# The first value product of a decoder layer's self-attention, computed one place earlier on TensorE and copied one place earlier on ScalarE

## The chip, the cores and the metric

The kernel runs on the 8 cores of one Trainium2 chip. Each core runs the same program on its own data; there is no traffic between the cores. The metric is the device time in microseconds of the slowest core. Five engines of a core work side by side, each through its own list of instructions in order: TensorE (PE in the profile, with its weight loads as PEld), VectorE (DVE), ScalarE (ACT), GpSimd (POOL) and SyncE (SP), which here only issues transfers. They meet by semaphores that the kernel places by hand.

## The reference

One decoder layer on x of shape (4, 256, 128): causal self-attention with 8 heads of width 128 and rotary embedding, cross-attention with 16 heads over a context of (4, 512, 128), then a causal attention with 16 heads and a mixture of 8 experts, with a layer norm after each. The part that the change touches is the first attention:

```python
q = jnp.einsum('bim,mhd->bhid', x, wq)
k = jnp.einsum('bim,mhd->bhid', x, wk)
v = jnp.einsum('bim,mhd->bhid', x, wv)
q = rope(q)
k = rope(k)
s = jnp.einsum('bhid,bhjd->bhij', q, k) / jnp.asarray(D_HEAD, q.dtype)
...
p = jax.nn.softmax(s, axis=-1)
o = jnp.einsum('bhij,bhjd->bhid', p, v)
return jnp.einsum('bhid,hdm->bim', o, wo)
```

## The kernel before, in words

A core has one batch entry and the rows of one half of the sequence; it needs keys and values of all 256 positions (two tiles of 128). Everything up to the experts is in fp32, some of it split into high and low parts. The weights of values and output are multiplied into one: `value_output_weights(g)` makes wv*wo for four heads (group g) in PSUM bank 7 (`WV`), ACT's `wvo_copy(g)` brings it to `wvo`, `head_values(g, t)` multiplies the tokens of tile t by it (one 128x512 product into the same bank 7), and `value_copy(g, t)` on ACT brings that to `v_sb`. So there are four such products, (0, 0), (0, 1), (1, 0) and (1, 1), and each must wait until bank 7 has been copied out.

All engines run a loop over k, written out in program order, in which the heads are pipelined. For head u the steps are:

- `head_rows(u)` on PE (L483): projections of queries and keys into PSUM
- rotation on DVE (L999, L1004), then the sum of its two halves on POOL (L1225, semaphore `a_sum`)
- `head_scores(u)` on PE (L463, L464), waits for `a_sum`
- maximum on DVE (L988), `head_exp(u)` on ACT (L833), reciprocal (L1013) and scaling (L1018, semaphore `a_prob`) on DVE
- transposes of the probabilities on PE (L507) at k = u + 3, their copy on ACT (L848)
- product with the values on PE (L517) at k = u + 4, which sums all heads into one bank; it needs both value copies of its group

Between these, the PE makes the keys and values of the cross-attention (`kv_tile(j)`, three fp32r products, L110 to L112), which ACT copies out (`kv_out(j)`, L802 and L804) or DVE and POOL take over. `high_xw(c)` on ACT (L794) and L1234 on POOL split the weights for it as they come in by DMA, in 4 pieces (L377). After the last head, DVE adds the residual and takes the statistics of the layer norm, POOL takes the power (L269) and then finishes the sums of the rotated keys (L1203, L1205), on which the scores of the cross-attention (L576) wait.

At k = 3 the PE's order is: transposes of head 0, `head_values(0, 0)`, `kv_tile(0)`, `head_scores(2)`, `head_values(0, 1)`, `kv_tile(1)`. ACT's is: `head_exp(1)`, copy of head 0's transposes, `value_copy(0, 0)`, `kv_out(0)`, `value_copy(0, 1)`, `kv_out(1)`.

Of the kernel before, what the change touches and what calls it, by code (L numbers as in the profile page):

```python
# [75 lines left out]
def wait(eng, sem, n):  # L76

    if n > 0:
        eng.wait_ge(sem, n)
# [13 lines left out]
def build(nc, ctx, a, out):  # L93
# [11 lines left out]
    def bank(i):  # L105
        return PS[:, i, :]
# [252 lines left out]
    def xw_step(k):  # L359
        return {3: 1, 4: 2, 6: 3}.get(k)  # L360

    with nc.Block() as block:
# [52 lines left out]
        def _(pe):  # L415
# [10 lines left out]
            def kv_tile(j):  # L426

                pe.wait_ge(c_lo, 1)
                ws = kv_columns(j)
                pe.wait_ge(x_wlo, XW_CHUNKS.index(ws.start // 512 * 512) + 1)  # L430
                earlier = [i for i in range(j) if KV_BANK[i] == KV_BANK[j]]
                if earlier:
                    drained(earlier[-1])
                elif KV_BANK[j] == WV:
                    pe.wait_ge(a_vsb, 4)
                elif KV_BANK[j] in (QK, QK + 1):
                    pe.wait_ge(a_rot, AH - 1 + KV_BANK[j] - QK)
                if j in KV_RING:
                    pe.wait_ge(x_qT, 2)
                if KV[j][0] == "key":  # L440
                    mm3(pe, bank(KV_BANK[j]), xw_hi[:, ws], xw_lo[:, ws], cT_hi[:], cT_lo[:]).then_inc(x_kv, 1)
                else:
                    t = slice(KV[j][2] * P, KV[j][2] * P + P)
                    mm3(pe, bank(KV_BANK[j]), cT_hi[:, t], cT_lo[:, t], xw_hi[:, ws], xw_lo[:, ws]).then_inc(x_kv, 1)

            def value_output_weights(g):

                pe.wait_ge(in_wvo[g], 16)
                wait(pe, a_vsb, 2 * g)
                for j in range(4):  # L450
                    last = pe.matmul(PS[:, WV, j * P:(j + 1) * P], awvo[:, g, 0, j, :], awvo[:, g, 1, j, :],
                                     start=True, stop=True)
                last.then_inc(a_W, 1)
# [3 lines left out]
            def head_scores(u):  # L457

                pe.wait_ge(a_sum, u + 1)
                wait(pe, a_prob, 2 * u - 2)  # L460
                s = PS[:, SB + u % 2, 0:3 * P]
                q, kk = rot[:, u % 2, 0, 0:S], rot[:, u % 2, 0, S:2 * S]
                pe.matmul(s[:, 0:S], q[:, 0:P], kk, start=True, stop=False, skip_group_check=True)  # L463
                pe.matmul(s[:, S:3 * P], q[:, P:S], kk[:, P:S], start=False, stop=True,  # L464
                          skip_group_check=True).then_inc(a_S, 1)

            def head_values(g, t):

                pe.wait_ge(a_wv, g + 1)
                wait(pe, a_vsb, 2 * g + t)  # L470
                ts = slice(t * P, (t + 1) * P)
                pe.matmul(bank(WV), xT[:, ts], wvo[:], start=True, stop=True).then_inc(a_V, 1)  # L472

            def head_rows(u):

                pe.wait_ge(in_xT, 16)
                pe.wait_ge(in_aw[u if u < 2 else u // 2 + 1], 16)
                earlier = [v for v in range(u) if ROWS_BANK[v] == ROWS_BANK[u]]
                if earlier:
                    pe.wait_ge(a_rot, earlier[-1] + 1)  # L480
                for j in range(2):
                    ws = slice(u * 256 + j * P, u * 256 + j * P + P)
                    last = pe.matmul(PS[:, ROWS_BANK[u], j * S:(j + 1) * S], aw[:, ws], xT[:], start=True, stop=True)  # L483
                last.then_inc(a_qk, 1)
# [11 lines left out]
            for k in range(1, AH + 4):  # L496
                if k == 1:
                    head_scores(0)
                    value_output_weights(0)
                if k in ROWS:  # L500
                    head_rows(ROWS[k])
                u = k - 3
                if 0 <= u < AH:
                    pe.wait_ge(a_prob, 2 * u + 2)
                    wait(pe, a_pT, u)
                    for j in range(3):
                        last = pe.transpose(PS[:, PT, j * P:(j + 1) * P],  # L507
                                            prob[:, u % 2, j * P:(j + 1) * P], ident)
                    last.then_inc(a_PT, 1)
                u = k - 4  # L510
                if 0 <= u < AH:
                    pe.wait_ge(a_pT, u + 1)
                    pe.wait_ge(a_rot, 3)
                    pe.wait_ge(a_vsb, 2 * (u // 4) + 2)
                    hs = slice(u * D, (u + 1) * D)
                    for j, (i, t) in enumerate(((0, 0), (0, 1), (1, 1))):
                        last = pe.matmul(PS[:, YB, i * D:(i + 1) * D], pT[:, u % 2, j * P:(j + 1) * P],  # L517
                                         v_sb[:, t, hs], start=(u == 0 and j == 0),
                                         stop=(u == AH - 1 and j > 0), skip_group_check=True)
                    last.then_inc(a_PV, 1)  # L520
                if k in (3, 6, 7):
                    head_values(k // 6, k % 6 % 3)
                if k in KV_MID:
                    kv_tile(KV_MID[k])
                u = k - 1
                if 1 <= u < AH:
                    head_scores(u)
                if k == 2:
                    head_rows(4)
                if k == 3:  # L530
                    head_values(0, 1)
                if k == 4:
                    value_output_weights(1)
                if k in KV_END:
                    kv_tile(KV_END[k])
# [246 lines left out]
        def _(act):  # L782
# [8 lines left out]
            def high_xw(c):  # L791
                cs = slice(XW_CHUNKS[c], XW_CHUNKS[c] + 512)
                act.wait_ge(in_xw[XW_CHUNKS[c] // 512], 16)
                act.copy(xw_hi[:, cs], xw[:, cs]).then_inc(x_whi, 1)  # L794

            def kv_out(j):
                kind, n, st = KV[j]
                if j in KV_DVE:
                    return
                act.wait_ge(x_kv, j + 1)  # L800
                if kind == "key":
                    act.copy(kT[:, n, st, :], bank(KV_BANK[j])).then_inc(x_kvout, 1)  # L802
                else:
                    act.copy(xv[:, st, 8 * n:8 * n + 8, :, :],  # L804
                             bank(KV_BANK[j]).rearrange("p (h a d) -> p h a d", h=8, a=2)).then_inc(x_kvout, 1)
# [4 lines left out]
            def wvo_copy(g):  # L810
                act.wait_ge(a_W, g + 1)
                act.copy(wvo[:], bank(WV)).then_inc(a_wv, 1)

            def value_copy(g, t):
                act.wait_ge(a_V, 2 * g + t + 1)
                act.copy(v_sb[:, t, g * 512:(g + 1) * 512], bank(WV)).then_inc(a_vsb, 1)
# [12 lines left out]
            def head_exp(u):  # L829
                act.wait_ge(a_max, u + 1)  # L830
                for i in range(2):
                    cols = slice(S * i, S + P * i)
                    act.activation(PS[:, SB + u % 2, cols], PS[:, SB + u % 2, cols], ACT.Exp,  # L833
                                   bias=nmax[:, u % 2, i:i + 1], scale=-1.0,
                                   accum_out=den[:, u % 2, i:i + 1])\
                       .then_inc(a_exp, 1)

            head_exp(0)
            high_xw(0)
            for k in range(2, AH + 3):  # L840
                u = k - 2
                if 1 <= u < AH:
                    head_exp(u)
                u = k - 3
                if 0 <= u < AH:
                    act.wait_ge(a_PT, u + 1)
                    wait(act, a_PV, u - 1)
                    act.copy(pT[:, u % 2, :], PS[:, PT, 0:3 * P]).then_inc(a_pT, 1)  # L848
                if k == 4:
                    wvo_copy(1)  # L850
                if k in (3, 6, 7):
                    value_copy(k // 6, k % 6 % 3)
                if k == 2:
                    wvo_copy(0)
                if k in KV_MID:
                    kv_out(KV_MID[k])
                if k == 3:
                    value_copy(0, 1)
                if k in KV_END:
                    kv_out(KV_END[k])  # L860
                if xw_step(k) is not None:
                    high_xw(xw_step(k))
# [533 lines left out]
```

## Time and profile before

| | us |
|---|---|
| median of 3 runs | 137.12 (137.08 to 152.33) |
| the profiled execution | 137.19 |
| its span on the slowest core, core 1 | 135.4 |
| spans of the 8 cores | 134.3 to 135.4 |
| mean granted TensorE clock of the 8 cores | 0.993 to 1.000 |

The profile is of one execution on its slowest core. The span runs from the first to the last instruction; the execution's own time is 1.8 us longer. Times within the span are counted from its start. A matmul in fp32 is recorded in more than one pass, so that one product gives two rows of the trace. Starts and ends of matmuls overlap by the depth of the array: in the timeline the next one starts before the end of the one ahead, in the chain of waits each piece counts only from there on.

### The profile page before, as it was taken

How to read it: one execution, taken by the hardware profiler on the slowest of the kernel's cores; microseconds unless marked ns; L12 is line 12 of the kernel's file. 1: busy time of each engine (PE TensorE's matmuls, PEld its weight loads, DVE VectorE, ACT ScalarE, POOL GpSimd, SP SyncE). 2: the span in 40 equal slices, each digit the busy share in tenths (PEclk: the TensorE clock that was granted, in tenths of full speed). 3: DMA queues.
4: the chain of work that ended last, by engine and by line, in shares of the span. 5: the costliest groups of instructions: out<-in, count | busy, mean ns of one | idle time of the engine just before them, and what ended most of it. 6: DMA issues, size and time to landing. Idle time of an engine off the chain costs nothing.

```text
span 135.4 us, 3088 instructions; the slowest of 8 cores (134.3 to 135.4 us)
## 1 busy us (share of the span) xinstructions
PE 125.4 (93%) x1152; PEld 89.8 (66%) x1152; DVE 88.5 (65%) x229; ACT 69.9 (52%) x173; POOL 79.4 (59%) x86
## 2 busy tenths in 40 slices
PE   6999699999999998999999999989889999999980
PEld 2377468997788667567757756645655665699970
DVE  0349999989797746427868867664289872376331
ACT  3042768674873628553452550500398975377640
POOL 3305955999999798899699699934303421020001
PEclk9999999999999999999999999999999999999997
DMA  4999999920000699950000000000000000000000
GB/s 111 170 240 293 304 281 333 293 79 0 2 2 5 192 236 300 315 207 0 5 0 5 0 5 0 0 5 0 0 2 0 0 5 0 0 7 0 0 0 19
DMA packets 5342, 11.56 MB, mean 85 GB/s; under 512 B 848, under 2 KB 2256, under 8 KB 5328
## 3 DMA queue, kind: packets, MB, share of 16 engines
q1 hardware_dynamic: 4896, 10.85, 27.2%
q10 hardware_dynamic: 432, 0.52, 1.7%
q8 instruction: 9, 0.15, 0.5%
q14 instruction: 5, 0.04, 0.1%
HBM read 11.31 MB, written 0.07 MB: 84 GB/s over the span
## 4 chain that ended last, share of the span: by engine, by line
PE 62%; DVE 13%; issue 12%; POOL 8%; ACT 3%; POOLq 0%; DVEq 0%; ACTq 0%
PE PS L576 7%; PE PS L117 7%; PE PS L619 7%; PE PS L483 5%; PE PS L517 4%; DVE xrd L1045 4%; PE PS L691 4%; PE PS L632 3%; POOL kT L1205 3%; POOL kT L1203 3%; PE PS L472 3%; PE PS L463 2%; PE PS L507 2%; ACT f_hi L911 2%; PE PS L702 2%
## 5 line engine op out<-in xcount | busy, mean ns | idle before, releaser
L890 ACT ACTIVATE arena_x<-PS 128x1024 f32<-128x1024 f32 x16 | 15.5, 1023 | 16.7 <-PE PS L576 16.7
L1041 DVE TENSOR_SCALAR arena_x<-arena_x 128x1024 f32<-128x1024 f32 x16 | 15.3, 977 | 10.6 <-ACT arena_x L890 10.6
L117 PE MATMUL PS<-idle 128*128 128x512 bf16 x51 | 15.9, 448 | 1.3 <-POOL idle L1208 1.3
L576 PE MATMUL PS<-qS,kT 32*128 32x256 f32 x256 | 16.1, 387 | 0.7 <-POOL kT L1205 0.3
L619 PE MATMUL PS<-arena_x,xv 128*32 128x256 f32 x256 | 15.4, 381 | 0.4 <-DVE arena_x L1041 0.4
L576 PEld LDWEIGHTS PS<-qS,kT 32*128 32x128 f32 x256 | 12.6, 184 | 4.2 <-issue 3.1
L1225 POOL TENSOR_TENSOR arena_a<-arena_a 128x512 f32<-128x512 f32 x8 | 10.2, 1280 | 6.7 <-DVE arena_a L1004 6.7
L619 PEld LDWEIGHTS PS<-arena_x,xv 128*32 128x32 f32 x256 | 8.0, 110 | 6.6 <-DVE arena_x L1041 1.2
L958 ACT ACTIVATE k_t<-PS,arena_a 128x128 f32<-128x128 f32 x32 | 9.1, 368 | 5.2 <-PE PS L763 5.2
L1258 POOL TENSOR_TENSOR xs_b<-arena_x 128x512 f32<-128x512 f32 x6 | 9.7, 1629 | 3.5 <-DVE arena_x L1041 3.5
L1258 POOL TENSOR_TENSOR xs<-arena_x 128x512 f32<-128x512 f32 x8 | 11.3, 1434 | 0.6 <-DVE arena_x L1041 0.6
L1004 DVE TENSOR_TENSOR arena_a<-PS,arena_a 64x512 f32<-64x512 f32 x16 | 11.0, 688 | 0.2
L117 PEld LDWEIGHTS PS<-idle 128*128 128x128 bf16 x51 | 5.7, 113 | 7.8 <-issue 3.9
L1045 DVE RECIPROCAL xrd<-PS 128x256 f32<-128x256 f32 x4 | 7.0, 1758 | 4.3 <-PE PS L591 1.8
L763 PE MATMUL PS<-nT,arena_a 128*128 128x128 f32 x64 | 8.6, 278 | 0.0
L1289 POOL TENSOR_TENSOR frc<-fden,minus 128x4 f32<-128x4 f32 x3 | 3.0, 1010 | 9.1 <-ACT arena_x L920 9.1
L776 PE MATMUL PS<-arena_a,k_t 128*128 128x128 f32 x64 | 8.3, 275 | 0.0
L483 PE MATMUL PS<-xT,arena_a 128*128 128x256 f32 x32 | 8.1, 381 | 0.1
L244 POOL TENSOR_TENSOR lno_r<-lno_mv,half 128x1 f32<-128x1 f32 x1 | 0.5, 548 | 12.9 <-DVE lno_mv L234 12.9
L763 PEld LDWEIGHTS PS<-nT,arena_a 128*128 128x128 f32 x64 | 7.8, 192 | 0.4 <-ACT nT L952 0.4
L920 ACT ACTIVATE arena_x<-PS,fmx 128x256 f32<-128x256 f32 x16 | 7.5, 487 | 0.5 <-DVE fmx L1090 0.4
L776 PEld LDWEIGHTS PS<-arena_a,k_t 128*128 128x128 f32 x64 | 7.7, 192 | 0.0
(174 smaller groups left out, 286.3 us busy)
## 6 DMA issues: line engine op xcount, KB each, us to landing
arena_a<-in_experts SPq DMA_DIRECT2D x8, 514.0 KB, 9.7
arena_a<-in_pack SPq DMA_DIRECT2D x2, 512.0 KB, 9.5
arena_x<-in_pack SPq DMA_DIRECT2D x4, 256.0 KB, 11.2
arena_a<-in_pack SPq DMA_DIRECT2D x3, 256.0 KB, 9.2
xwq<-in_pack SPq DMA_DIRECT2D x1, 512.0 KB, 11.9
x_wo<-in_pack SPq DMA_DIRECT2D x1, 512.0 KB, 12.7
f_wqk<-in_pack SPq DMA_DIRECT2D x1, 512.0 KB, 13.0
fc_b<-in_fc_b SPq DMA_DIRECT2D x1, 512.0 KB, 13.5
```

The source lines that it names most:

```text
L117: pe.matmul(o, idle[:, 0:P], idle[:], start=True, stop=True)
L483: last = pe.matmul(PS[:, ROWS_BANK[u], j * S:(j + 1) * S], aw[:, ws], xT[:], start=True, stop=True)
L576: last = pe.matmul(PS[:, SB + i, c * S:(c + 1) * S], kT[r, n, part, ks], qS[r, n % 2, part * S:(part + 1) * S], start=(part == 0), stop=(p ...
L619: last = pe.matmul(PS[32 * i:32 * i + 32, out_bank(n), part * S:(part + 1) * S], xv[:, 2 * j + c, 4 * n + i, part, :], xp[:, s % 2, i, c, ...
L763: last = pe.matmul(PS[:, HB + k % 2, f * P:(f + 1) * P], experts[:, k, W1 + f * P:W1 + (f + 1) * P], nT[:], start=True, stop=True)
L776: last = pe.matmul(PS[:, EB[e % 3], 0:D], hT[:, e % 2, f, :], experts[:, e, W2 + f * D:W2 + (f + 1) * D], start=(f == 0), stop=(f == FT - 1))
L890: act.activation(xp[:, s % 2, 2 * m:2 * m + 2, :, :].rearrange("p i c n -> p (i c n)"), PS[:, SB + 2 * m:SB + 2 * m + 2, :].rearrange("p a ...
L1004: last = dve.tensor_tensor(rot[to, u % 2, 1, :].rearrange(both, w=2), raw[fr, :].rearrange(both, w=2), a_rope[fr, 1, :].unsqueeze(1).to_br ...
L1041: dve.tensor_scalar(p, p, CLIP_LO, CLIP_HI, ALU.max, ALU.min).then_inc(x_clip, 1)
L1045: dve.reciprocal(xrd[:], PS[:, QB, 0:S]).then_inc(x_rd, 1)
L1225: pool.tensor_tensor(rot[:, k % 2, 0, :], rot[:, k % 2, 0, :], rot[:, k % 2, 1, :], ALU.add)\
L1258: pool.tensor_tensor(to, xp[:, s % 2, hs, 0, :], xp[:, s % 2, hs, 1, :], ALU.add).then_inc(x_s2, 1)
```

## The change

On the PE, `head_values(0, 0)` moves from behind the transposes of head 0 to ahead of them. On ACT, `value_copy(0, 0)` moves from behind the copy of these transposes to ahead of head 1's exponentials, out of the loop. `wvo_copy(0)` is written ahead of the loop too, where it runs at the same place as before. The other three value products and their copies stay.

```diff
@@ TensorE @@
                 if k in ROWS:
                     head_rows(ROWS[k])
+                if k == 3:
+                    head_values(0, 0)
                 u = k - 3
                 if 0 <= u < AH:
                     pe.wait_ge(a_prob, 2 * u + 2)
...
                     last.then_inc(a_PV, 1)
-                if k in (3, 6, 7):
-                    head_values(k // 6, k % 6 % 3)
+                if k in (6, 7):
+                    head_values(1, k - 6)
                 if k in KV_MID:
                     kv_tile(KV_MID[k])
@@ ScalarE @@
             head_exp(0)
             high_xw(0)
+            wvo_copy(0)
+            value_copy(0, 0)
             for k in range(2, AH + 3):
...
                 if k == 4:
                     wvo_copy(1)
-                if k in (3, 6, 7):
-                    value_copy(k // 6, k % 6 % 3)
-                if k == 2:
-                    wvo_copy(0)
+                if k in (6, 7):
+                    value_copy(1, k - 6)
```

The PE's instructions around the transposes of head 0, before and after in one piece. PS is PSUM, const holds the identity for the transposes, wvo and xT are the operands of the value product; L509 is L507 with its line number after the change:

```order
 L464 MATMUL PS<-arena_a 128x128
 L483 MATMUL PS<-xT,arena_a 128x256 x2
-L507 MATMUL PS<-const,arena_a 128x128 x3
 L472 MATMUL PS<-wvo,xT 128x512
+L509 MATMUL PS<-const,arena_a 128x128 x3
 L110 MATMUL PS<-cT_hi,xw_hi 128x512
 L111 MATMUL PS<-cT_lo,xw_hi 128x512
```

The value product stands between head 4's projections and the three transposes now, and kv tile 0 follows the transposes directly.

ACT from the second part of head 0's exponentials on, before. v_sb is the values' tile, arena_a of L848 the transposed probabilities, kT the keys of kv tile 0:

```order
L833 ACTIVATE PS,den<-PS,nmax 128x128
L794 CAST xw_hi<-arena_x 128x512
L812 COPY wvo<-PS 128x512
L833 ACTIVATE PS,den<-PS,nmax 128x256
L833 ACTIVATE PS,den<-PS,nmax 128x128
L848 COPY arena_a<-PS 128x384
L816 COPY v_sb<-PS 128x512
L802 COPY kT<-PS 128x512
```

And ACT after the change, with the semaphores that each waits for (the lines are two to four further on):

```order
L835 ACTIVATE PS,den<-PS,nmax 128x128
L796 CAST xw_hi<-arena_x 128x512 [waits in_xw0]
L814 COPY wvo<-PS 128x512 [waits a_W]
L818 COPY v_sb<-PS 128x512 [waits a_V]
L835 ACTIVATE PS,den<-PS,nmax 128x256 [waits a_max]
L835 ACTIVATE PS,den<-PS,nmax 128x128
L852 COPY arena_a<-PS 128x384 [waits a_PT]
L804 COPY kT<-PS 128x512 [waits x_kv]
```

The copy of the values, which waits for the value product, has moved in front of the two exponentials of head 1.

## Rows read from the trace of the kernel before

**Rows 1.** The page: busy time of the PE, and the chain's shares by engine.

```profile
PE 125.4 (93%) x1152; PEld 89.8 (66%) x1152; DVE 88.5 (65%) x229; ACT 69.9 (52%) x173; POOL 79.4 (59%) x86
...
PE 62%; DVE 13%; issue 12%; POOL 8%; ACT 3%; POOLq 0%; DVEq 0%; ACTq 0%
```

**Rows 2.** Stretches: length, busy PE, PEld, DVE, ACT, POOL; clock, DMA share, GB/s.

```profile
17.00:30.00 13.00, 12.97 (x75) 10.89 (x76) 12.00 (x36) 9.31 (x29) 9.79 (x9) 1.00 0.81 255
30.00:44.00 14.00, 14.00 (x85) 11.39 (x85) 11.70 (x37) 8.55 (x25) 13.71 (x12) 1.00 0.01 2
```

**Rows 3.** The chain that ended last, in order of time: start, length, what.

```profile
17.57 0.86 PE PS L472 x2
...
52.95 2.01 PE PS L576 x32
```

**Rows 4.** Timeline of the PE, 14 to 20 us: start, length, instruction, [idle before, releaser].

```profile
14.40 0.70 PE L463 MATMUL PS<-arena_a 128*128 128x256 f32 x2 [0.30 <-POOL arena_a L1225]
14.94 0.38 PE L464 MATMUL PS<-arena_a 128*128 128x128 f32 x2
15.16 1.03 PE L483 MATMUL PS<-xT,arena_a 128*128 128x256 f32 x4
17.03 0.55 PE L507 MATMUL PS<-const,arena_a 128*128 128x128 f32 x3 [0.84 <-DVE arena_a L1018]
...
18.97 0.59 PE L463 MATMUL PS<-arena_a 128*128 128x256 f32 x2
19.40 0.38 PE L464 MATMUL PS<-arena_a 128*128 128x128 f32 x2
```

**Rows 5.** Timeline of ACT, 14 to 20 us.

```profile
14.89 0.61 ACT L794 CAST xw_hi<-arena_x 128x512 fp32r<-128x512 f32 x1
15.40 0.59 ACT L812 COPY wvo<-PS 128x512 f32<-128x512 f32 x1
17.65 0.45 ACT L833 ACTIVATE PS<-PS,nmax 128x256 f32<-128x256 f32 x1 [1.66 <-DVE nmax L988]
...
18.82 0.60 ACT L816 COPY v_sb<-PS 128x512 f32<-128x512 f32 x1
19.30 0.61 ACT L802 COPY kT<-PS 128x512 f32<-128x512 f32 x1
```

**Rows 6.** Timeline of the DVE, 19 to 28 us.

```profile
19.60 0.17 DVE L1013 RECIPROCAL rden<-den 128x2 f32<-128x2 f32 x1
...
21.75 1.39 DVE L1004 TENSOR_TENSOR arena_a<-PS,arena_a 64x512 f32<-64x512 f32 x2
23.34 0.17 DVE L1013 RECIPROCAL rden<-den 128x2 f32<-128x2 f32 x1 [0.21 <-ACT PS L833]
...
25.49 1.39 DVE L1004 TENSOR_TENSOR arena_a<-PS,arena_a 64x512 f32<-64x512 f32 x2
27.45 0.17 DVE L1013 RECIPROCAL rden<-den 128x2 f32<-128x2 f32 x1 [0.57 <-ACT PS L833]
```

**Rows 7.** Timeline of POOL: sums of heads 1 and 2, last rotation, layer norm.

```profile
13.07 1.27 POOL L1225 TENSOR_TENSOR arena_a<-arena_a 128x512 f32<-128x512 f32 x1 [0.85 <-DVE arena_a L1004]
...
16.81 1.28 POOL L1225 TENSOR_TENSOR arena_a<-arena_a 128x512 f32<-128x512 f32 x1
...
41.45 2.51 POOL L1194 TENSOR_TENSOR kT<-kT,x_cos 128x512 f32<-128x512 f32 x2
44.78 0.71 POOL L269 TENSOR_TENSOR ln_r<-ln_v,half 128x2 f32<-128x2 f32 x1 [0.82 <-DVE ln_v L264]
```

**Rows 8.** SP's first issue of an x_w piece, and line L377's landing times.

```profile
4.00 0.43 SPq L377 DMA_DIRECT2D arena_x<-in_pack  x1
...
DMA to landing us min/median/max: 8.6/11.2/12.7
```

**Rows 9.** Timeline of the PE on core 6, and on core 3.

```profile
16.22 0.55 PE L507 MATMUL PS<-const,arena_a 128*128 128x128 f32 x3 [0.83 <-DVE arena_a L1018]
...
16.52 0.55 PE L507 MATMUL PS<-const,arena_a 128*128 128x128 f32 x3 [1.34 <-DVE arena_a L1018]
```

## The prediction

> **What bounds the kernel now.** I read the page's busy shares and the shares of the chain first, then the chain in order of time, then the timeline of each engine between 12 and 53 us, which is where the edit lies. [rows 1] name the TensorE: busy for 93% of the span and 62% of the chain. The table of stretches [rows 2] says how hard: from 17 to 30 us the PE is busy for 12.97 of 13 us and from 30 to 44 us for 14.00 of 14, at a granted clock of 1.00, so in the loop over the heads each microsecond of PE work that goes, or is put into an idle piece, is worth its length as long as nobody else becomes late. One idle piece is left just ahead of that dense run: the transposes of head 0's probabilities start at 17.03 us after 0.84 us of idle time, released by the DVE that writes the probabilities [rows 4]. The PE's row before that wait, head 4's projections, ends at 16.19. The chain has the first value product right behind these transposes [rows 3].
>
> **The value product in the gap.** head_values(0, 0) is one 128x512 fp32 product, recorded as two passes; in the chain it holds the PE for 0.86 us [rows 3]. The edit takes those 0.86 us from behind the transposes and offers them to the 0.84 us in front of them. When can it start? In a flow the next instruction starts some 0.16 us before the modelled end of the one ahead (the scores' first part ends at 18.97 + 0.59 = 19.56, the next row starts at 19.40 [rows 4]), so the array is free at about 16.03. Its weights and its operand wvo need ACT's wvo copy, which ends at 15.40 + 0.59 = 15.99 [rows 5]; a release seems to take about 0.06 us (POOL's sum for head 1 ends at 14.34, the PE's scores start at 14.40 [rows 4, 7]), so 16.05. The product then lets the next instruction start at 16.91, or, if its weight load is not hidden, about 0.1 us later. The probabilities release the transposes at 17.03 either way. So they start between 0 and 0.1 us later than now, and 0.76 to 0.86 us of work have gone from behind them.
>
> **Who is late next.** Behind the transposes the PE now has kv tile 0 and then head_scores(2). These start at 18.97 now [rows 4], and would start at 18.11 with the product gone. But they wait for POOL's sum of head 2, which ends at 16.81 + 1.28 = 18.09 [rows 7] and does not move: POOL works back to back there. With the 0.06 us of release that is 18.15, a gain of 0.82 us and no longer 0.86. A scores start that comes out of a wait is also slower: from 14.40 to 14.94 is 0.54 us, from 18.97 to 19.40 is 0.43 us [rows 4], so 0.11 us are lost there. Gain: 0.82 - 0.11 = 0.71 us. If the transposes are 0.1 us late, the scores are not stalled but start at 18.21, a gain of 0.76. Bounds of this term: 0.71 and 0.86; I take 0.71, since the stalled row is the nearest one.
>
> The row of such a wait shows the weight load starting with the matmul at 14.40, not ahead of it. The Trainium skill (TensorE: Matmul & The Clock Gate, Part 2, the step on LDWEIGHTS) says that the PE pulls weight loads ahead of matmuls in flight, so that the next tile's weights load while the present one streams; if that held for the load that itself needs the awaited sum, the 0.11 us would not be lost and the sum would be 0.82 in place of 0.71.
>
> **The copy on ACT.** value_copy(0, 0) now stands in front of head_exp(1). wvo_copy(0) keeps its place; it is only written elsewhere. ACT is idle for 1.66 us in front of head 1's exponentials, until 17.65 [rows 5]. The product ends at 17.07 to 17.17, the copy starts then, and the next ACT instruction can follow 0.48 us behind the start of such a copy (18.82 to 19.30 [rows 5]): 17.55 to 17.68. So head 1's exponentials come at 17.65 or at most 0.05 us later. What is queued behind the waiting copy are these exponentials, and the DVE's reciprocal of head 1 waits for them; it runs at 19.60 without idle time, and the exponentials are through before 18.82, where ACT's next copies stand [rows 5, 6], so at least 0.78 us of cover hides the delay. Behind the exponentials ACT has the copy of the transposed probabilities and then kv tile 0's copy, which no longer has the value copy ahead of it: it can start at 18.82, where the value copy stands now, in place of 19.30 [rows 5], so kv tile 1, which reuses its bank and comes after the second value product, finds the bank free. head_values(0, 1) needs the value copy, now done by 17.8. Cost of the ACT part: nothing.
>
> **Does the rest of the loop pass 0.71 us on?** The DVE is the engine to fear. It is busy for 12.00 of the 13 us from 17 to 30 [rows 2], and its work up to the rotation of head 4, which ends at 21.75 + 1.39 = 23.14, does not depend on the moved time. But it then waits for ACT's exponentials, for 0.21 us at 23.34 and for 0.57 us at 27.45 [rows 6], and both times ACT had itself been waiting for the PE. Together 0.78 us: with everything on PE and ACT 0.71 us earlier, head 2's reciprocal gains only the first 0.2 us, and head 3's, for which the DVE is free at 25.49 + 1.39 - 0.20 = 26.68, runs at 27.45 - 0.71 = 26.74. From there the DVE goes with the PE. The PE does not feel the smaller shift in between: head 2's probabilities are ready at about 24.1, its transposes would start at 26.15 - 0.71. POOL is the second: it works without a break up to 41.45 + 2.51 = 43.96 and then idles for 0.82 us until the layer norm's statistics are there at 44.78 [rows 7]. Even if POOL gains nothing, those 0.82 us let the 0.71 through. Behind that stands POOL's serial run of sums up to the second scores at 52.95 [rows 3], which starts with that layer norm and so moves as a whole; from there on every step of the chain hangs on the one before. The experts' transfers are issued when the last head's output is done, 0.71 us earlier, into DMA engines with a share of 0.01 [rows 2], and nobody waits for them.
>
> **Sum.** The profiled execution took 137.19 us with a span of 135.4 (the slowest core), 1.8 us lying around the span. 135.4 - 0.71 = 134.7, or 136.48 for that execution; against the median of the runs, 137.12, it is 136.41. The gap is on all eight cores, between 0.83 us (core 6) and 1.34 us (core 3) [rows 9], so whichever core is slowest gains. Forecast: **136.4 us**, the mechanism's bounds 136.26 (0.86) and 136.41 (0.71), with a scatter between executions of up to 0.3% (0.4 us): 136.0 to 136.8 for this case alone. A measurement of this kernel tells about 2% from no change; this is 0.5%, so the verdict should be no change.
>
> **Rivals.**
> - **The DVE keeps the time.** If the waits of 0.21 and 0.57 us were not PE's doing through ACT, the DVE's own stream would set the loop and hand out nothing, or only part. For it speaks the DVE's 12.00 of 13 us; against it, that its waits are there and that later in the loop it waits again. Time: 136.8 to 137.1. Chance 0.13.
> - **A late transfer now holds the transposes (slower).** The wvo copy stands on ACT behind the cast of the first x_w piece, at 14.89 [rows 5]. Its DMA is issued at 4.00 and the transfers of this kind land 8.6 to 12.7 us after issue [rows 8], so between 12.6 and 16.7. If it lands later than 14.89, the value product and, new, the transposes behind it move by the same time. Before, the product had 17.41 - 16.05 = 1.36 us of slack there. The change is even when the cast is 0.71 us late (15.6) and loses 1.36 - 0.71 = 0.65 us when it is 1.36 us late: 137.8. Against it: no core shows a DMA wait at that cast. Chance 0.04.
> - **The clock falls.** The granted clock is 1.00 over 27 us without a gap [rows 2], which is the 2.4 GHz level, so closing one more gap of 0.84 us should not change it; if a denser PE lowered it somewhere, the loop's 27 us would be the first to grow, and 3% of them already gives 137.2. The Trainium skill (TensorE: Matmul & The Clock Gate, Part 1, the note on the peak-current limiter) says that a die goes down to 13/16 of its clock once three of its cores run dense matmuls; by that rule the loop would take 27 x 3/13 = 6.2 us more, an estimate from that page. By the rule, the trace does not agree, with the means of the eight cores at 0.993 to 1.000 in the table above. Chance 0.02.
> - **More than the product.** A gain over 0.9 us would need POOL's sum of head 2 to come earlier too; nothing of the edit does that. 136.0 or less: chance 0.04.
>
> **How the numbers follow.** The forecast's case has 0.77. The range takes in its own scatter and the DVE case up to no gain: 136.0 to 137.1. Faster by over 2% would be under 134.4 us, slower by over 2% over 139.9: 0.01 and 0.02, the latter for the clock.
>
> **What the changed profile would show.** The value product (first L472 row) at about 16.05, ahead of head 0's transposes; their idle time down from 0.84 to under 0.1; the scores of head 2 at 18.15 with a short wait for POOL; the value copy near 17.1 on ACT and head 1's exponentials still at 17.6 to 17.7; DVE's waits of 0.21 and 0.57 us down to about 0 and 0.1; POOL's idle time before the layer norm's power still there; the end of the loop's products 0.7 us earlier and the span at 134.7. It is wrong if the transposes start over 0.2 us later than now, if a new DVE or POOL wait turns up on the PE's rows between 17 and 43 us, or if the loop ends earlier and the sums behind it do not.

## The result and the profile after

| | before | after |
|---|---|---|
| median of the runs, us | 137.12 | 136.44 (136.32 to 136.61, 5 runs) |
| ratio, with its 95% interval | | 0.9952 (0.9937 to 0.9966) |
| profiled execution, us | 137.19 | 136.38 |
| its span on the slowest core, us | 135.4 (core 1) | 134.6 (core 0) |

The change takes 0.7 us, 0.5%. A difference under 2% counts as no change here, so that is the verdict; the interval of the ratio still excludes 1. Executions in which two or more of the cores ran at a lower granted clock (mostly 0.82 to 0.84; they occur with both kernels) are left out of all comparisons here.

The two profiles are of different cores, and each core enters the loop at its own time. So times are compared from a common mark: the scores of head 1, which on both cores start out of a wait for POOL (14.40 us before [rows 4], 14.33 after). All times after are 0.07 us earlier for that reason alone.

The PE's timeline after, over the stretch of [rows 4] (start, length, instruction, idle time before it and its releaser):

```profile
14.33 0.70 PE L463 MATMUL PS<-arena_a 128*128 128x256 f32 x2 [0.30 <-POOL arena_a L1227]
14.87 0.39 PE L464 MATMUL PS<-arena_a 128*128 128x128 f32 x2
...
15.97 1.12 PE L472 MATMUL PS<-wvo,xT 128*128 128x512 f32 x2
16.96 0.55 PE L509 MATMUL PS<-const,arena_a 128*128 128x128 f32 x3
...
17.58 0.39 PE L111 MATMUL PS<-cT_lo,xw_hi 128*128 128x512 f32 x1
17.81 0.39 PE L112 MATMUL PS<-cT_hi,xw_lo 128*128 128x512 f32 x1
18.07 0.70 PE L463 MATMUL PS<-arena_a 128*128 128x256 f32 x2
18.60 0.38 PE L464 MATMUL PS<-arena_a 128*128 128x128 f32 x2
```

The wait of 0.84 us before the transposes is gone, and the transposes start 2.63 us behind the mark, as before (17.03 - 14.40). The value product fills the gap: from its row to theirs it is 0.99 us. Of these the product itself needs 0.96, which is what it takes in run e4 below, where nothing else holds the next row; the last 0.03 are still a wait for the DVE. Head 2's scores start 3.74 us behind the mark in place of 4.57: 0.83 us earlier. But their first part takes 0.53 us to the next row, like the one at 14.33 (0.54), and not 0.43 as in [rows 4]. They waited for POOL, but their row shows no idle time, because the end that the profile models for kv tile 0 (17.81 + 0.39 = 18.20) reaches past their start. The weight loads, PE's second lane, show the wait:

```profile
15.97 0.30 PEld L472 LDWEIGHTS PS<-wvo,xT 128*128 128x128 f32 x2 [0.26 <-ACT wvo L814]
16.96 0.31 PEld L509 LDWEIGHTS PS<-const,arena_a 128*128 128x128 f32 x3 [0.69 <-DVE arena_a L1020]
...
18.07 0.30 PEld L463 LDWEIGHTS PS<-arena_a 128*128 128x128 f32 x2 [0.30 <-POOL arena_a L1227]
```

At each of the three waits the load starts with the release and not ahead of it, and the matmul starts with the load. Where nothing is waited for it is otherwise. This is the load for head 2's scores in the kernel before:

```profile
18.74 0.41 PEld L463 LDWEIGHTS PS<-arena_a 128*128 128x128 f32 x2
```

Its matmul starts at 18.97 [rows 4], 0.23 us behind it. The Trainium skill (TensorE: Matmul & The Clock Gate, Part 2) says that TensorE's queue can pull weight loads ahead of matmuls in flight. In this flow the trace agrees; at the three waits it does not show that, and the row of such a wait gave the right size. It is not only that the load's own data are missing: the value product loads its weights from xT (in the kernel the first operand of its matmul), which has been there since the first projections, and waits for the other operand, wvo. Its load starts with the release all the same.

ACT and the DVE after (timelines; [rows 5] and [rows 6] answer to them):

```profile
15.33 0.59 ACT L814 COPY wvo<-PS 128x512 f32<-128x512 f32 x1
17.14 0.58 ACT L818 COPY v_sb<-PS 128x512 f32<-128x512 f32 x1 [1.22 <-PE PS L472]
17.62 0.46 ACT L835 ACTIVATE PS<-PS,nmax 128x256 f32<-128x256 f32 x1
...
18.78 0.61 ACT L804 COPY kT<-PS 128x512 f32<-128x512 f32 x1
```

```profile
19.53 0.17 DVE L1015 RECIPROCAL rden<-den 128x2 f32<-128x2 f32 x1
...
23.09 0.17 DVE L1015 RECIPROCAL rden<-den 128x2 f32<-128x2 f32 x1
...
26.66 0.17 DVE L1015 RECIPROCAL rden<-den 128x2 f32<-128x2 f32 x1
```

Head 1's exponentials start at 17.62, 0.04 us later against the mark, and the reciprocal of head 1 does not notice. The DVE's waits of 0.21 and 0.57 us are both gone: head 3's reciprocal runs 12.33 us behind the mark in place of 13.05, 0.72 us earlier.

POOL after (answers to [rows 7]), and the first of the stretches (answers to [rows 2]):

```profile
16.74 1.28 POOL L1227 TENSOR_TENSOR arena_a<-arena_a 128x512 f32<-128x512 f32 x1
...
40.81 2.52 POOL L1196 TENSOR_TENSOR kT<-kT,x_cos 128x512 f32<-128x512 f32 x2
43.96 0.71 POOL L269 TENSOR_TENSOR ln_r<-ln_v,half 128x2 f32<-128x2 f32 x1 [0.64 <-DVE ln_v L264]
```

```profile
17.00:30.00 13.00, 13.00 (x79) 10.93 (x79) 12.69 (x37) 9.77 (x29) 10.43 (x9) 1.00 0.79 259
```

POOL's sum of head 2 ends at 18.02 and releases the scores 0.05 us later. Kv tile 0 alone would have let them start at 18.04 (17.81 and the 0.23 us that a pass of it takes), so this wait takes 0.03 us of the gain, and the slower start behind it 0.10. The DVE is now busy for 12.69 of the 13 us, where it was 12.00. The layer norm's power on POOL starts 29.63 us behind the mark; it was 44.78 - 14.40 = 30.38. So 0.75 us arrive at the end of the loop, and from there on the chain has the same steps as before and carries them on:

```profile
52.14 2.01 PE PS L578 x32
```

The second scores of the cross-attention were 38.55 us behind the mark [rows 3] and are now 37.81: 0.74. The span is 0.8 us shorter, of which 0.07 are the mark's.

### The profile page after: what moved, and what is told of

Its sections match the earlier page's. It is cut to its first block, busy times and chain, and to the rows that moved or that the text cites. A ratio compares the mean times of both kernels' runs of the same rounds, so it can differ in the third digit from the quotient of the medians.

```text
span 134.6 us, 3088 instructions; the slowest of 8 cores (133.6 to 134.6 us)
## 1 busy us (share of the span) xinstructions
PE 125.4 (93%) x1152; PEld 89.6 (67%) x1152; DVE 88.5 (66%) x229; ACT 69.8 (52%) x173; POOL 79.5 (59%) x86
## 4 chain that ended last, share of the span: by engine, by line
PE 62%; DVE 13%; issue 12%; POOL 9%; ACT 3%; POOLq 0%; DVEq 0%; ACTq 0%
PE PS L578 7%; PE PS L117 7%; PE PS L621 7%; PE PS L483 5%; PE PS L519 4%; DVE xrd L1047 4%; PE PS L693 4%; PE PS L634 3%; POOL kT L1207 3%; POOL kT L1205 3%; PE PS L472 3%; PE PS L463 3%; PE PS L509 2%; ACT f_hi L913 2%; PE PS L704 2%
```

## The experiments

In the traces I use the distance from the mark (start of head 1's scores) to the DVE's first addition of the residual, which is the end of the loop: 43.39 - 14.40 = 28.99 us before, 42.57 - 14.33 = 28.24 us after. It hardly depends on the core: in the profile before it is 28.99 to 29.09 us on the six cores whose scores of head 1 show such a wait, in the profile after 28.24 to 28.31 on the five. When a core enters the loop is left out by it; that differs between cores by over 1 us, and goes into the time of a run.

| run | what | time, us | ratio to before (95%) | mark to end of loop, us |
|---|---|---|---|---|
| before | | 137.12 | | 28.99 |
| after | | 136.44 | 0.9952 (0.9937 to 0.9966) | 28.24 |
| e1 | PE half alone | 137.19 | 1.0000 (0.9978 to 1.0021) | 29.02 |
| e2 | ACT half alone | 137.72, 137.74 | | 29.45 |
| e3 | before, wvo copy late | 137.24, 137.50 | | 29.27 |
| e4 | after, wvo copy late | 137.53, 138.51 | | 29.75 (core 1) |
| e5 | before, gap filled | 137.17 | 1.0003 (0.9986 to 1.0021) | 28.99 |
| e6 | after, more in the gap | 136.54 | 0.9970 (0.9952 to 0.9989) | 28.69 |
| e7 | after, last key sums later | 137.37 | 1.0032 (1.0013 to 1.0051) | 28.27 |
| e8 | after, lT first | 136.23 | 0.9934 (0.9913 to 0.9955) | 28.25 |
| e9 | after, again | 136.39 | 0.9946 (0.9931 to 0.9961) | 28.28 |
| e10 | e8, again | 136.17 to 136.23 | 0.9938 (0.9921 to 0.9954) | 28.26 (core 3) |

e2 to e4 have two times each and so no interval; what is said of them rests on the trace.

**e1, the PE half alone.** The edit of the PE stays, ACT is as before. Against the kernel after:

```diff
             high_xw(0)
-            wvo_copy(0)
-            value_copy(0, 0)
...
-                if k in (6, 7):
-                    value_copy(1, k - 6)
+                if k in (3, 6, 7):
+                    value_copy(k // 6, k % 6 % 3)
+                if k == 2:
+                    wvo_copy(0)
```

> The value product stands ahead of head 0's transposes, but its copy stays where it was on ACT, behind head 1's exponentials and the copy of the transposes. My theory is that the whole gain needs both halves: the copy then still starts at 18.82 and ends at 19.42, so the second value product, which reuses the bank, can't start before 19.45 (it starts at 19.62 in the kernel before), and of this 0.17 us a start out of a wait takes back 0.1. Gain about 0.1 us: 137.0. The rival, that the place on the PE alone brings the gain, expects 136.4, with the second value product at 18.9.

The PE's timeline, the second value product and the scores ahead of it, and the copy on ACT that it waits for:

```profile
18.16 0.70 PE L463 MATMUL PS<-arena_a 128*128 128x256 f32 x2
...
19.59 1.10 PE L472 MATMUL PS<-wvo,xT 128*128 128x512 f32 x2 [0.51 <-ACT v_sb L818]
...
18.84 0.60 ACT L818 COPY v_sb<-PS 128x512 f32<-128x512 f32 x1
```

No gain at all (29.02): the 0.8 us won in front of the scores turn into a wait for bank 7. The product that had 0.17 us to win starts at 19.59, later than the 19.45 I had put down: the copy ends at 19.44, nearly as expected, but the product follows it by 0.15 us and not by the 0.03 I had allowed. The start out of a wait takes the rest. So the gain of 0.1 us that I had expected is missing too, ACT's half is needed, and the rival falls.

**e2, the ACT half alone.** The PE is as before, ACT as after. Against the kernel after:

```diff
-                if k == 3:
-                    head_values(0, 0)
                 u = k - 3
...
-                if k in (6, 7):
-                    head_values(1, k - 6)
+                if k in (3, 6, 7):
+                    head_values(k // 6, k % 6 % 3)
```

> The copy stands ahead of head 1's exponentials, the value product stays behind head 0's transposes. My theory: the product ends at 18.43, its copy holds ACT until 18.94, so the exponentials start 1.3 us late (18.94 in place of 17.65), end at 19.86, and the DVE's reciprocal of head 1 comes at 19.9 in place of 19.60; kv tile 0's copy starts at about 20.1 in place of 19.30 and kv tile 1 waits for it for about 0.25 us. Loss 0.2 to 0.3 us: 137.3 to 137.4. The rival, that ACT has cover for this too, expects 137.1.

ACT's, the PE's and the DVE's rows in its trace:

```profile
18.49 0.59 ACT L816 COPY v_sb<-PS 128x512 f32<-128x512 f32 x1 [2.48 <-PE PS L472]
18.97 0.46 ACT L833 ACTIVATE PS<-PS,nmax 128x256 f32<-128x256 f32 x1
...
20.89 0.47 PE L110 MATMUL PS<-cT_hi,xw_hi 128*128 128x512 f32 x1 [0.23 <-ACT kT L802]
...
19.92 0.17 DVE L1013 RECIPROCAL rden<-den 128x2 f32<-128x2 f32 x1 [0.34 <-ACT PS L833]
```

The mechanism is the expected one, in each row, but the loss is 0.46 us (29.45) and not 0.2 to 0.3. The wait of kv tile 1 is shown as 0.23 us, which counts from the modelled end of the product ahead; in a flow the next row would start some 0.16 us before that end, as in [rows 4]. That makes 0.39 us. The first pass of the tile then takes 0.31 us to the next row (21.20) in place of 0.23, another 0.08, together 0.47. The rival, that ACT has cover for this too, falls, and so the PE's half is needed as well.

**e3 and e4, a late wvo copy.** This is the slower rival of the prediction, made by hand in both kernels: three copies on ACT between the cast and the wvo copy. They delay the wvo copy alone; a late transfer would delay the cast in front of it too.

```diff
             head_exp(0)
             high_xw(0)
+            for to in (kT[:, 3, 0, :], kT[:, 3, 1, :], k_t2[:, 0, :]):
+                act.copy(to, cT[:])
```

> The kernel before with three extra 128x512 copies on ACT, into buffers not in use yet, between the cast of the first x_w piece and the wvo copy; by the pitch of 0.51 us this makes the wvo copy 1.53 us late, as a late transfer would. The value product starts at about 17.6 in place of 17.41, head 1's exponentials still at 17.65: 0.2 to 0.3 us slower, 137.3 to 137.4.

> The changed kernel with the same three copies. The value product at about 17.6, and behind it head 0's transposes at about 18.5 in place of 17.03, kv tile 0, then the scores of head 2 at about 19.7 in place of 18.15. By the mechanism redone row by row, what the product displaces at a lateness of 1.53 us is only the three transposes: 0.4 to 0.5 us slower than the kernel before with the same copies, 137.8. By the price in the prediction (1.36 - 0.71) it would be 0.65 us slower than that kernel, 138.0. If transposes late by 1.5 us cost nothing, 136.5.

In e3 (slowest core, core 6; mark at 14.42) the PE's rows are:

```profile
17.05 0.55 PE L507 MATMUL PS<-const,arena_a 128*128 128x128 f32 x3 [0.85 <-DVE arena_a L1020]
17.62 1.12 PE L472 MATMUL PS<-wvo,xT 128*128 128x512 f32 x2
...
19.28 0.59 PE L463 MATMUL PS<-arena_a 128*128 128x256 f32 x2
```

In e4 on core 1 (mark at 14.24):

```profile
17.45 1.12 PE L472 MATMUL PS<-wvo,xT 128*128 128x512 f32 x2 [1.42 <-ACT wvo L814]
18.41 0.49 PE L509 MATMUL PS<-const,arena_a 128*128 128x128 f32 x3
...
19.44 0.59 PE L463 MATMUL PS<-arena_a 128*128 128x256 f32 x2
...
20.25 0.62 ACT L804 COPY kT<-PS 128x512 f32<-128x512 f32 x1
...
21.02 0.47 PE L110 MATMUL PS<-cT_hi,xw_hi 128*128 128x512 f32 x1
```

e3 came out as expected: its loop is 0.28 us longer than before. The product stands at the same distance from the mark in both (3.20 and 3.21 us). Head 2's scores come 4.86 and 5.20 us behind it, and the end of the loop 29.27 and 29.75: e4 is 0.48 us slower than e3. So the order of the change does lose if the wvo copy is late, with the sign of the rival, but by 0.48 us and not by the 0.65 of the prediction; the price redone for e4 had 0.4 to 0.5. Of these, 0.34 us are there at head 2's scores: the three transposes, which now can't run in the product's wait. The other 0.14 us come behind them. Kv tile 1 (L110) starts at 21.02, out of a wait for ACT's copy of kv tile 0, which ends at 20.87: the late product has delayed ACT's exponentials, and these the copy.

On core 7, the slowest of e4 (136.7 us), the PE was idle for longer, 1.97 us, and something else shows. First its timeline, then its stretches with the clock in the third column from the right:

```profile
16.66 1.18 PE L472 MATMUL PS<-wvo,xT 128*128 128x512 f32 x2 [1.97 <-ACT wvo L814]
...
18.71 0.63 PE L111 MATMUL PS<-cT_lo,xw_hi 128*128 128x512 f32 x1
```

```profile
16.00:17.60 1.60, 0.94 (x2) 0.44 (x3) 1.59 (x7) 0.61 (x2) 1.14 (x1) 1.00 0.88 294
17.60:21.00 3.40, 3.40 (x12) 2.89 (x11) 1.92 (x5) 2.36 (x7) 1.28 (x1) 0.50 1.02 321
21.00:25.00 4.00, 4.00 (x23) 3.19 (x22) 2.98 (x9) 2.88 (x8) 1.13 (x1) 1.00 0.97 311
```

From 17.6 to 21 us the granted clock is 0.50, which is the 1.2 GHz level, and a pass of a kv tile takes 0.63 us (L111 here) where it takes 0.39 in the profile after. The other seven cores waited 1.42 to 1.69 us at the same place and stayed at 1.00.

**e5 and e6, is the gap free, and is it full?** Three bf16 matmuls on a tile of zeros, whose result nobody uses, in front of head 0's transposes: in e5 in the kernel before, in e6 in the kernel after behind the moved product. In e5 the line `if k == 3` is new too.

```diff
                 if k == 3:
+                    keep_clock(pe, 3, bank(PT))
```

> The kernel before with three idle bf16 128x512 matmuls into an unused bank right ahead of head 0's transposes, 0.65 us of PE time. If the gap of 0.84 us is free for any work, nothing changes: transposes still released by the DVE, time 137.1. If work there costs its length, 137.8.

> The changed kernel with the same three idle matmuls behind the moved value product. My theory says that the gap is full and the PE now sets the loop: the transposes start 0.6 us later, the scores of head 2 no longer stall (0.1 us won back): 0.5 us slower than the changed kernel, 136.9 to 137.0. If there were still room, 136.4.

The PE's transposes in e5, whose mark is at 14.27:

```profile
16.90 0.55 PE L509 MATMUL PS<-const,arena_a 128*128 128x128 f32 x3 [0.20 <-DVE arena_a L1020]
```

And head 2's scores in e6, whose mark is at 13.90:

```profile
18.19 0.59 PE L463 MATMUL PS<-arena_a 128*128 128x256 f32 x2
```

In e5 the DVE still releases the transposes, 2.63 us behind the mark, and the loop is as long as before (28.99): work in the gap is free. In e6 the same work costs 0.45 us (28.69 against 28.24), near the expected 0.5. The scores start 4.29 us behind the mark, 0.55 later, and unstalled (0.59, not 0.70), which gives 0.1 back. The time did not come out as expected: 136.54 us and not 136.9 to 137.0. Against the kernel after that is a loss of 0.1 us by the times and of 0.25 by the ratios, with intervals that overlap. For the profiled execution the trace has the reason: the slowest core of e6 had its mark 0.43 us earlier than that of the kernel after (13.90, 14.33), and so both spans are 134.6. The trace is the firmer witness. The gap is full, and the PE sets the loop.

That has a price which the slowest cores do not show. On core 0 of e5 and on core 7 of e8 the projections ahead of the gap start after 0.42 and 0.35 us of idle time that no engine's work explains. There the transposes start 2.93 and 3.07 us behind the mark, and the loop ends at 29.23 and 28.64: 0.24 and 0.39 us later than on the slowest cores of the same runs. A full gap passes on a delay that the empty one of 0.84 us had room for.

**e7, who releases the second scores?** The last two key sums on POOL go behind the first additions of the cross-attention's loop:

```diff
-            pool.wait_ge(x_kprod, 4)
-            for which in range(2):
-                key_sums(3, which, k_t2)
...
+                if s == 0:
+                    pool.wait_ge(x_kprod, 4)
+                    for which in range(2):
+                        key_sums(3, which, k_t2)
```

> The changed kernel with POOL's last two key sums (for the last quarter of the heads) moved from in front of the cross-attention's loop to behind its first additions. The chain puts the PE's wait of 0.34 us before the second scores down to the last of these sums. The code only asks for the first quarter's sums and for the exponentials of the scores before, so one theory (A) says that ACT's exponentials, which end at the same time, release them: wait and time stay, 136.4. Theory B, that the sums do, as the prediction had it: the wait goes, 0.3 us faster, 136.1.

The PE's row of the second scores:

```profile
51.76 2.01 PE L578 MATMUL PS<-qS,kT 32*128 32x256 f32 x32 [0.34 <-issue]
```

The sums are gone from there and the wait of 0.34 us is still there. From the residual's addition to these scores it is 9.57 us, as in the kernel after (52.14 - 42.57). Theory B falls. What I had not seen is that the sums would hurt at their new place: the time is 137.37 us, 0.9 more. The trace shows it in two steps. The DVE clips the exponentials before the PE multiplies them with the values, and the two clips behind the second scores, beside which the moved sums now run, take 3.29 us; the product with the values waits. A little later the PE's denominators, the sums of the exponentials, wait for POOL. These are e7's rows, the last one is the two clips in the kernel after:

```profile
54.88 3.29 DVE L1043 TENSOR_SCALAR arena_x<-arena_x 128x1024 f32<-128x1024 f32 x2 [1.52 <-ACT arena_x L892]
...
58.23 1.93 PE L621 MATMUL PS<-arena_x,xv 128*32 128x256 f32 x32 [0.36 <-DVE arena_x L1043]
...
64.03 0.64 PE L593 MATMUL PS<-xs,ones 128*32 128x256 f32 x8 [0.87 <-POOL xs L1265]
...
55.26 1.61 DVE L1043 TENSOR_SCALAR arena_x<-arena_x 128x1024 f32<-128x1024 f32 x2 [2.01 <-ACT arena_x L892]
```

From the residual's addition the product is 0.42 us later than in the kernel after (16.04 in place of 15.62), the denominators 1.36 us (21.84 in place of 20.48). The slowest core of e7 had its mark 0.41 us earlier, which leaves the 1.0 us between the spans (135.6, 134.6); between the medians it is 0.93.

**e8, lT ahead of a kv copy on ACT.**

```diff
-            for j in KV_NORM:
+            for j in KV_NORM[:-1]:
                 kv_out(j)
...
                            scale=vec[:, V_LAT:V_LAT + 1]).then_inc(l_act, 1)
+            for j in KV_NORM[-1:]:
+                kv_out(j)
```

> The changed kernel with ACT's copy of the fourteenth kv tile moved from in front of the scaling of the layer norm's transposes (lT) to behind it. lT would start about 0.27 us earlier, the first query product follows; the second waits for that copy about 0.1 us. If the path layer norm, lT, queries, first scores, exponentials sets the time (theory A), 0.15 to 0.25 us faster than the changed kernel: 136.2. If POOL's sums set it (theory B), no change: 136.4.

ACT's exponentials, the PE's second scores and POOL's last sum, in its trace:

```profile
49.76 1.94 ACT L894 ACTIVATE arena_x<-PS 128x1024 f32<-128x1024 f32 x2 [1.74 <-PE PS L578]
...
51.80 2.01 PE L578 MATMUL PS<-qS,kT 32*128 32x256 f32 x32 [0.34 <-issue]
...
50.73 1.29 POOL L1209 TENSOR_TENSOR kT<-kT,k_t 128x512 f32<-128x512 f32 x1
```

The exponentials end at 51.70, the scores start at 51.80, and POOL's last sum ends only at 52.02. So the sums do not hold them; ACT does. From the residual's addition to the first scores it is 5.20 us in place of 5.46, to the second 9.30 in place of 9.57. Theory A holds. By its trace this kernel is 0.27 us ahead of the kernel after at the second scores; its time is 136.23 us, 0.66% less than before, with an interval that overlaps the other's.

**e9 and e10, both once more on one chip.**

> The changed kernel once more, beside the next one on the same chip. 136.4, and in the trace the layer norm's statistics 28.1 us behind the second scores' start (28.87 in the kernel before).

> The changed kernel with lT ahead of the copy of the fourteenth kv tile, as before: 0.25 us below the run beside it, 136.2; the first scores of the cross-attention 0.28 us earlier behind the same layer norm.

e9 repeats the result: 136.39 us and 28.28 us to the end of the loop. The 28.1 us of its expectation, from the second part of head 1's scores to the statistics, are 43.07 - 14.93 = 28.14 on its core 5. e10 has three times, 136.17, 136.19 and 136.23, against 136.18 to 136.50 of e9. The direction is that of e8, the step of 0.25 us between the two is not established by these times. The traces repeat it: from the residual's addition to the first scores it is 5.19 us on cores 0 to 3 of e10 and 5.45 to 5.48 us on the eight cores of e9.

## Why the prediction was right, and where it was not

- **The value product in the gap.** Right. The product starts 1.64 us behind the mark (1.65 was put down), needs 0.96 us (0.86 or 0.1 more was put down), and the transposes are released by the DVE as before, and not later. e5 shows that the gap is free, e6 that it is then full.
- **POOL's sum caps the gain, and the stalled start costs 0.11.** Right in both: the scores come 0.83 us earlier (0.82), their first part takes 0.10 us longer (0.11). 0.71 us was forecast, 0.75 arrived at the end of the loop and 0.68 in the medians.
- **The copy on ACT.** Right: the exponentials 0.04 us later, kv tile 0's copy earlier. That this half is needed, e1 shows: without it the gain is nil. That ACT's cover has an end, e2 shows: alone, this half loses 0.46 us. One size of the prediction does not hold everywhere: a release took the 0.06 us or so that it assumed at the waits of the changed kernel, but 0.15 us where ACT's copy frees a bank (e1, e2, e4).
- **The loop passes it on.** Right: DVE's two waits went, and POOL keeps 0.64 us of idle time before the layer norm. The rival of the DVE falls by that. But it is now busy for 12.69 of the 13 us, and its reciprocals of heads 2 and 3 follow its own work without idle time, so it stands next. That POOL works "without a break" up to the layer norm was too strong (9.79 us of 13 in [rows 2]); nothing hung on it.
- **"POOL's serial run of sums up to the second scores".** Wrong, and without effect on the sum. I took the chain's word for the releaser. Two things end at the same time there, as the timelines of POOL and ACT of the kernel after show:

```profile
50.81 1.28 POOL L1207 TENSOR_TENSOR kT<-kT,k_t 128x512 f32<-128x512 f32 x1
...
50.10 1.94 ACT L892 ACTIVATE arena_x<-PS 128x1024 f32<-128x1024 f32 x2 [1.78 <-PE PS L578]
```

  The sum ends at 52.09, the exponentials at 52.04, the scores start at 52.14, and the code does not ask for that sum. e7 and e8 show that the release is ACT's, whose path also starts with the layer norm; that is why the gain came through all the same. Here the prediction had luck: a path of ACT's that began elsewhere would have kept the gain back.
- **The slower rival's price.** Its sign is shown by e4 against e3; its size was wrong. I subtracted the gain of 0.71 us from the slack of 1.36, two numbers that do not belong together. By rows: kv tile 0 starts behind the product before (at 17.41 or later), behind product and transposes after. At a lateness L of the product that is max(17.41, 16.05 + L) + 0.86 against max(17.03, 16.91 + L) + 0.38, so the two are even at L of about 0.98 and the loss ends at 0.38, to which the waits on ACT add. Measured at L = 1.55 (3.20 - 1.65): 0.34 us at head 2's scores, 0.48 at the end of the loop.
- **The clock.** Nothing of the kind in the profiled execution of the kernel after: its stretches stand at 1.00 up to the last matmul, and the means of its eight cores at 0.993 to 1.000, as before. e4's core 7 shows a fall on the other side, after the PE had been idle, not when it was denser.

## What to carry to other kernels

An idle piece of the bounding engine was worth the work that fitted into it, less what the next wait behind it took: look for that next releaser (here POOL's sum, which ends 0.05 us before the scores start) before adding up durations, and count a start out of a wait (0.08 to 0.11 us here). A step that is moved on one engine must take its copy on the other engine with it, or the buffer hands the time back. Where the chain names a releaser and another engine ends within 0.1 us of it, read the code's waits before building on the name.

## What the runs showed of the hardware

- On a full PE a wait costs more than its row shows: 0.23 us shown in e2, 0.46 us lost.
- A weight load behind a wait did not start before the release, even where only the other operand (0.26 us, the value product after) was waited for; in a flow the load for head 2's scores stood 0.23 us ahead of its matmul.
- From the end of ACT's copy out of a PSUM bank to the start of the matmul that reuses the bank it was 0.15 us (e1 19.44 to 19.59, e2 20.74 to 20.89, e4 20.87 to 21.02). From the end of the wvo copy to the product that reads wvo it was 0.05 us (15.92 to 15.97, after).
- In e4 the granted clock of one core, behind an idle PE of 1.97 us, stood at 0.50 from 17.6 to 21.0 us; the other seven, with 1.42 to 1.69 us, stayed at 1.00.
- The DVE's clip of 128x1024 in SBUF takes 0.69 us alone. In e7 a clip that began while POOL's addition ran took 1.67 us:

```profile
51.54 1.26 POOL L1256 TENSOR_TENSOR xs<-arena_x 128x512 f32<-128x512 f32 x1 [2.29 <-DVE arena_x L1043]
...
50.77 0.69 DVE L1043 TENSOR_SCALAR arena_x<-arena_x 128x1024 f32<-128x1024 f32 x1 [2.99 <-ACT arena_x L892]
51.69 1.67 DVE L1043 TENSOR_SCALAR arena_x<-arena_x 128x1024 f32<-128x1024 f32 x1 [0.23 <-ACT arena_x L892]
```

  The Trainium skill (SBUF — State Buffer, Who interferes with whom) says that a tensor_scalar in a 2-port mode and GpSimd lock each other out for a whole instruction, and that the first to issue wins. By the rule, the trace agrees: POOL's addition ends at 52.80, and the clip ends 0.56 us after that. The kernel after has such long clips too (1.66 us at 59.37, beside an addition on POOL). What is new in e7 are those beside the moved sums: the two clips of 3.29 us in place of 1.61, and the 0.42 us at the product behind them. No run separates the rule from another cause of the longer clips.
